# Values of the second attention by one product, a block transposition and a spreading on GpSimd; transposes moved between the scores

**Profile.** The page is one execution under the profiler, slowest core; times in us unless marked ns, Lnnn a source line. Parts: engine busy times, 40 slices in busy tenths (PEclk is TensorE's granted clock), DMA queues, the critical chain, the costliest instruction groups (busy, mean ns, idle before and its releaser), DMA issues. The chain is left out here.

```text
span 1870.4 us, 51593 instructions
## 1 busy us (share of the span) xinstructions
PE 1705.6 (91%) x16594; PEld 1437.6 (77%) x16594; DVE 1436.6 (77%) x5244; ACT 1152.1 (62%) x3345; POOL 946.7 (51%) x1255
## 2 busy tenths in 40 slices
PE   5899999999999999999999994699999999999997
PEld 3777777877777777777777773588888888888886
DVE  4778787787777877877777763689887888888875
ACT  2777777777777776776777772355555545554552
POOL 1766666666666666666666652143333333433322
PEclk8999999999999999999999996799999999999998
DMA  4323223223233232232232321000001100000000
GB/s 163 76 72 81 71 71 77 73 71 79 69 75 75 72 79 67 72 82 65 72 80 69 78 49 32 12 2 19 19 19 25 30 19 19 19 19 18 18 18 19
DMA packets 104442, 100.28 MB, mean 54 GB/s; under 512 B 20673, under 2 KB 70722, under 8 KB 103874
## 3 DMA queue, kind: packets, MB, share of 16 engines
q1 hardware_dynamic: 103392, 96.79, 20.4%
q10 hardware_dynamic: 866, 1.26, 0.2%
HBM read 22.47 MB, written 8.39 MB: 16 GB/s over the span
## 5 line engine op out<-in xcount | busy, mean ns | idle before, releaser
L286 POOL TENSOR_TENSOR qk<-turned_ab,swapped_b 128x512 f32<-128x512 f32 x256 | 327.4, 1279 | 402.0 <-DMA swapped_b<-turned_ab 358.4
L435 DVE SCALAR_TENSOR_TENSOR turned_ab<-qk_p,bqk_sb,turn_sb 128x512 f32<-128x512 f32 x512 | 360.3, 745 | 209.7 <-PE qk_p L534 187.1
L354 ACT ACTIVATE probs<-scores,neg_max 128x256 f32<-128x256 f32 (+1 forms) x1024 | 416.0, 424 | 20.1 <-DVE neg_max L446 19.1
L340 ACT ACTIVATE probs_T<-turned_p 128x768 f32<-128x768 f32 x256 | 208.0, 812 | 233.9 <-PE turned_p L582 233.9
L446 DVE CUSTOM_DVE_ANT_0 scores<-scores,mask_sb 128x256 f32<-128x256 f32 (+1 forms) x1024 | 334.6, 389 | 12.6 <-issue 6.8
L582 PE MATMUL turned_p<-ident,probs 128*128 128x128 f32 x1536 | 222.5, 281 | 56.5 <-ACT heads_T L346 52.2
L1122 PEld LDWEIGHTS down<-w_sb,mid 128*128 128x128 f32 x2048 | 248.3, 192 | 11.6 <-ACT mid L886 1.4
L886 ACT ACTIVATE mid<-up 128x512 f32<-128x512 f32 x256 | 149.5, 607 | 167.1 <-PE up L1113 161.9
L1122 PE MATMUL down<-w_sb,mid 128*128 128x128 f32 x2048 | 250.6, 276 | 1.0 <-DVE acc L968 1.0
L296 POOL TENSOR_SCALAR probs<-probs,inv 128x256 f32<-128x256 f32 x512 | 245.2, 493 | 0.0
L534 PE MATMUL qk_p<-x_hl,w_hl 128*128 128x256 f32 x1536 | 238.6, 291 | 5.1 <-DVE turned_ab L435 5.1
(11 more groups left out here) (116 smaller groups left out, 2740.5 us busy)
## 6 DMA issues: line engine op xcount, KB each, us to landing
swapped_b<-turned_ab SPq DMA_DIRECT2D x1024, 64.0 KB, 2.0
x_in<-in_x SPq DMA_DIRECT2D x32, 128.0 KB, 2.2
x_res<-in_x SPq DMA_DIRECT2D x32, 128.0 KB, 2.3
x<-x_new SPq DMA_DIRECT2D x32, 128.0 KB, 1.9
xb<-x SPq DMA_DIRECT2D x16, 256.0 KB, 3.2
xr<-x SPq DMA_DIRECT2D x16, 256.0 KB, 3.1
out<-fin SPq DMA_DIRECT2D x64, 64.0 KB, 1.8
w_sb<-in_w SPq DMA_DIRECT2D x2, 1024.0 KB, 8.1
```

The costliest lines, as they stand in the source:

```text
L286: pool.tensor_tensor(qk[row.parity][:, side, 2 * j:2 * j + 2, :], turned_ab[n % 4][:, 0, :, :], swapped_b[n % 4][:, :, :], ALU.add).then_i ...
L340: act.activation(probs_T[u % 2][:, :], turned_p[:, 0:2 * KEYS], ACT.Copy).then_inc(probsT_copied, 1)
L354: last = act.activation(probs[u % 4][:, h, at:at + keys], scores[u % 2][:, h, at:at + keys], ACT.Exp, scale=-1.0, bias=neg_max[u % 4][:, t ...
L435: last = dve.scalar_tensor_tensor(out=turned_ab[n % 4][:, :, c, :], in0=part, scalar=bqk_sb[:, col:col + 1], in1=turn_sb[:, side, :, :], o ...
```

**Timings so far.**

| what | before |
|---|---|
| median of the executions | 1869.13 us |
| the profiled execution, device time | 1872.28 us |
| its span in the profile | 1870.4 us |
| TensorE (PE) busy over the span | 1705.6 us, 91% |
| VectorE (DVE) busy over the span | 1436.6 us, 77% |
| ScalarE (ACT) busy | 1152.1 us, 62% |
| GpSimd (POOL) busy | 946.7 us, 51% |
| eight stretches of 30 us from 1300 us, mean of each: PE, DVE, ACT, POOL busy | 28.54, 25.22, 15.38, 10.14 us |
| TensorE's granted clock in these stretches | 1.00 |
| first and last start of the 64 instructions that write `v_x` | 1190.6 us and 1814.9 us |

**Task.**

```python
hn = layernorm(x, ln1_w, ln1_b)
q, k, v = split(hn @ in_proj_w.T + in_proj_b)          # 16 heads of 8
scores = einsum('sbnd,tbnd->bnst', q, k) / sqrt(8)     # causal over s, t < 32
probs = softmax(where(causal, scores, -inf))
attn = einsum('bnst,tbnd->sbnd', probs, v).reshape(s, b, h)
x1 = x + attn @ out_proj_w.T + out_proj_b
hn2 = layernorm(x1, ln2_w, ln2_b)
gates = top-2 of softmax(hn2 @ router_w.T)              # 8 experts
hmid = gelu(einsum('th,ehf->tef', hn2, w1))             # 256 wide
y = einsum('tef,efh->th', hmid * gates, w2)
x = x + layernorm(x1 + y)
```

**Change tried.** The values become one 128 x 512 product of the permuted value columns of `w_in2` with `hnT` (its output has features in the partitions and tokens along the row); VectorE transposes it in blocks of 32 x 32 into `v_T`; GpSimd spreads `v_T` with the mask into `v_x` in one instruction of 128 x 2048 elements, placed in its program after the chain of the next chunk's root. TensorE runs the transposes of `z2` between the second and the third product of scores, and `second(t, 7)` after `first(m, 0)` instead of before the router's product; VectorE runs `router_math(m, 0)` before `gate(t, 7)`. The exponential is split in halves of the chunk's columns.

```diff
-        USES = [(f"s{j}", 0, s_less, 4, j + 1) for j in range(4)]
-        USES += [("t2", -1, hn2_copied, 1, 1), ("logits", -1, route, 11, 2)]
-        USES += [(f"v{j}", 0, v_spread, 4, j + 1) for j in range(4)]
+        USES = [("s0", 0, s_less, 4, 1), ("s1", 0, s_less, 4, 2), ("t2", -1, hn2_copied, 1, 1),
+                ("s2", 0, s_less, 4, 3), ("s3", 0, s_less, 4, 4), ("logits", -1, route, 11, 2), ("v", 0, v_turned, 1, 1)]
         USES += [("t1", 1, hn_copied, 1, 1), ("o", 0, o_copied, 1, 1), ("q", 1, q_spread, 4, 4),
                  ("k", 1, k_spread, 4, 4), ("r", 0, ln2, 4, 1)]
         BANK = {use[0]: i % BANKS for i, use in enumerate(USES)}
...
                     pool.tensor_tensor(root1[:, 5, :], root1[:, 4, :], half_neg[:, :], ALU.pow).then_inc(ln1_root, 1)
                     pool.wait_ge(ln1_root, nxt.count(7, 6))
                     pool.tensor_tensor(root1[:, 6, :], root1[:, 5, :], root1[:, 1, :], ALU.mult).then_inc(ln1_root, 1)
+                if i.exists():
+                    pool.wait_ge(v_turned, i.count(1, 1))
+                    wait(pool, o_ready, i.count(1, 0))
+                    pool.tensor_tensor(v_x[:, :, :].rearrange("p c (g n f) -> p (c g) n f", g=4, n=4),
+                                       v_T[:, :].rearrange("p (a f) -> p a f", f=HD2).unsqueeze(2).to_broadcast([128, 4 * CC, 4, HD2]),
+                                       vm_sb[:, 0:32].rearrange("p (n f) -> p n f", n=4).unsqueeze(1).to_broadcast([128, 4 * CC, 4, HD2]),
+                                       ALU.mult).then_inc(v_spread, 1)
+                if nxt.exists():
                     pool.wait_ge(ln1, nxt.count(3, 3))
                     pool.tensor_tensor(y0[nxt.parity][:, :, :], y0[nxt.parity][:, :, :],
                                        bo2_sb[:, :].unsqueeze(1).to_broadcast([128, CT, D]), ALU.add).then_inc(y0_biased, 1)
...
                         wait(act, r_ready, i.count(1, 0))
                         act.activation(oT[:, :], bank[BANK["o"]][:, :], ACT.Identity, bias=bin_sb[:, 2:3]).then_inc(o_copied, 1)
                     if k == 0 and i.exists():
-                        act.wait_ge(s_less, i.count(4, 4))
-
                         wait(act, p_step, i.count(4, 0))
-                        act.activation(p_exp[:, :, :, :], s_sub[:, :, :, :], ACT.Exp, scale=HD2 ** -0.5).then_inc(p_ready, 1)
+                        for half in range(2):
+                            of = slice(half * CC // 2, (half + 1) * CC // 2)
+                            act.wait_ge(s_less, i.count(4, 2 * half + 2))
+                            act.activation(p_exp[:, of, :, :], s_sub[:, of, :, :], ACT.Exp, scale=HD2 ** -0.5).then_inc(p_ready, 1)
                     if m.exists():
                         gelu(m, k)
                     if k == 5 and nxt.exists():
                         act.wait_ge(t1_ready, nxt.count(1, 1))
-                        wait(act, v2_ready, nxt.count(4, 0))
+                        wait(act, v2_ready, nxt.count(1, 0))
                         act.activation(hnT[:, :], bank[BANK["t1"]][:, :], ACT.Identity, bias=ln_sb[:, 1:2],
                                        scale=ln_sb[:, 0:1]).then_inc(hn_copied, 1)
                     if k >= 5 and nxt.exists():
...
             def less_maxima(i):
-                wait(dve, p_ready, i.count(1, 0))
+                wait(dve, p_ready, i.count(2, 0))
                 for j in range(4):
                     s = bank[BANK[f"s{j}"]][:, :].rearrange("p (a b) -> p a b", b=ROWS)
                     to = smax[:, 4 * j:4 * j + 4, :].rearrange("p c g -> p (c g)")
...
                     if k == 0:
                         if i.exists():
                             less_maxima(i)
+                        if m.exists():
+                            router_math(m, 0)
                         if t.exists():
                             gate(t, 7)
-                        if m.exists():
-                            router_math(m, 0)
                     if k == 0 and nxt.exists():
                         dve.wait_ge(xb_loaded[nxt.parity], nxt.count_of_parity(16, 16))
                         statistics(xb[nxt.parity], st1, mv1, ln1, nxt, 3, 1)
                     if k == 1 and i.exists():
-                        dve.wait_ge(p_ready, i.count(1, 1))
+                        dve.wait_ge(p_ready, i.count(2, 2))
                         dve.tensor_reduce(p_sum[:, :, :].rearrange("p c g -> p (c g)"),
                                           p_exp[:, :, :, :].rearrange("p c g t -> p (c g) t"), AXIS_X, ALU.add).then_inc(p_step, 1)
                         dve.wait_ge(p_step, i.count(4, 1))
...
                         normalise(xb[nxt.parity], mv1, root1[:, 6, :], z1).then_inc(ln1, 1)
                         if nxt.static and nxt.number() == 0:
                             split_w1()
-                    if k == 3 and i.exists():
-                        wait(dve, o_ready, i.count(1, 0))
-                        for j in range(4):
-                            dve.wait_ge(v2_ready, i.count(4, j + 1))
-                            dve.tensor_tensor(v_x[:, 4 * j:4 * j + 4, :], bank[BANK[f"v{j}"]][:, :].rearrange("p (c f) -> p c f", c=4),
-                                              vm_sb[:, :].unsqueeze(1).to_broadcast([128, 4, D]), ALU.mult).then_inc(v_spread, 1)
                     if k == 2 and i.exists():
                         dve.wait_ge(p_step, i.count(4, 3))
                         wait(dve, o_ready, i.count(1, 0))
                         dve.transpose(p_T[:, :, :, :].rearrange("p c g t -> p (c g t)"),
                                       p_exp[:, :, :, :].rearrange("p c g t -> p (c g t)")).then_inc(p_step, 1)
+                        dve.wait_ge(v2_ready, i.count(1, 1))
+                        wait(dve, v_spread, i.count(1, 0))
+                        dve.transpose(v_T[:, :], bank[BANK["v"]][:, :]).then_inc(v_turned, 1)
                     if k == 4 and t.exists():
                         dve.wait_ge(gated, t.count(8, 8))
                         statistics(acc[t.parity], st3, mv3, ln3, t, 4, 1)
...
                     last = pe.transpose(bank[BANK[name]][:, t * 128:(t + 1) * 128], src[:, t, :], id_sb[:, :])
                 last.then_inc(done, 1)
+            def score(i, banks):
+
+                for j in banks:
+                    wait_bank(pe, f"s{j}", i)
+                    b = bank[BANK[f"s{j}"]]
+                    pe.matmul(b[:, :], id_half[:, :], m32_sb[:, :, :], start=True, stop=False, skip_group_check=True)
+                    for n in range(4):
+                        c = 4 * j + n
+                        last = pe.matmul(b[:, n * 128:(n + 1) * 128], q_x[:, c, :, :], k_x[:, c, :, :],
+                                         start=False, stop=True, skip_group_check=True)
+                    last.then_inc(s_ready, 1)
+
             def step(i):
                 nxt, m, t = i + 1, i + -1, i + -2
                 for k in range(8):
...
                         if i.exists():
                             pe.wait_ge(q_spread, i.count(4, 4))
                             pe.wait_ge(k_spread, i.count(4, 4))
-                            for j in range(4):
-                                wait_bank(pe, f"s{j}", i)
-                                b = bank[BANK[f"s{j}"]]
-                                pe.matmul(b[:, :], id_half[:, :], m32_sb[:, :, :], start=True, stop=False, skip_group_check=True)
-                                for n in range(4):
-                                    c = 4 * j + n
-                                    last = pe.matmul(b[:, n * 128:(n + 1) * 128], q_x[:, c, :, :], k_x[:, c, :, :],
-                                                     start=False, stop=True, skip_group_check=True)
-                                last.then_inc(s_ready, 1)
+                            score(i, (0, 1))
                         if m.exists():
                             transposes("t2", z2, lambda: pe.wait_ge(ln2, m.count(4, 4)), t2_ready, m, i)
-                        if t.exists():
-                            second(t, 7)
+                        if i.exists():
+                            score(i, (2, 3))
                         if m.exists():
                             pe.wait_ge(hn2_copied, m.count(1, 1))
                             wait_bank(pe, "logits", i)
...
                             last.then_inc(l_ready, 1)
                     if m.exists():
                         first(m, k)
+                    if k == 0 and t.exists():
+                        second(t, 7)
                     if k == 0 and i.exists():
-                        for j in range(4):
-                            wait_bank(pe, f"v{j}", i)
-                            for n in range(4):
-                                tokens = ROWS * (4 * j + n)
-
-                                for g in range(4):
-                                    last = pe.matmul(bank[BANK[f"v{j}"]][32 * g:32 * g + 32, n * D:(n + 1) * D],
```

(13 more changed lines are left out.)

**After the run.** The edit cost 1.8% of the run time.

The changed kernel takes 1909.34 us (median of four executions, 1887.5 to 1912.25), the kernel before 1870.8 us beside it (four executions): a ratio of 1.0177, 95% interval 1.0098 to 1.0255. The change makes the kernel slower by about 38 us by the medians; the ratio goes by the means of the executions and stands for 33 us, because one of the four of the changed kernel took only 1887.5 us. The forecast was 1880 us, slower, with a range of 1843 to 1908 us: the median lies 1.3 us above that range, the ratio times 1869.13 us (1902 us) inside it.

A forecast was written before the change was run, and what follows sets the result against it. TensorE was taken as the limit, VectorE's fixed order next; the order takes back TensorE's 3.2 us a chunk and more, so 0.7 us a chunk over 15 chunks adds 11 us: 1880 us, range 1843 to 1908 us.

The forecast's parts named there:

- 1.4 us of room: Second part, each chunk: VectorE's accumulation frees the third second-product's PSUM buffer 1.4 us before TensorE uses it.
- What TensorE saves: Second part, value products: one product of about half a microsecond replaces 3.70 us, saving TensorE 3.2 us a chunk.
- The order gives it back: Last expert's accumulation waits 2.6 us, VectorE slips about 2 us; TensorE loses its 3.2 us and 0.5 to 1 us more.
- GpSimd adds little: Spreading of the values: GpSimd gains 5.1 us a chunk but ends near where TensorE needs them, so adds little.
- a slow side: Spreading: VectorE may stretch GpSimd's 5.1 us and hold the value product, up to 2 us a chunk, 1905 us.
- The way to the other side: Softmax starts early enough to cancel the slip; TensorE keeps 1.5 us a chunk, 1845 us; faster by over 0.5%: 0.27.
- The sum: Second part: 0.7 us a chunk lost over 15 chunks, 11 us more, 1880 us; slower by over 0.5%: 0.48.

**Why the prediction was right in direction and too small.**

**What the main cause is.** The change costs about 38 us because two new waits of TensorE outweigh what it saves. The larger is GpSimd's spreading of `v_x`, which holds VectorE's normalisation `y`, and through `z` TensorE: 46 us. With the spreading begun about 3 us earlier, counted to `y`, the changed kernel fell from 1909.34 to 1863.67 us, and with the last expert put back as well from 1875.53 to 1829.78 us. The other is the new place of the last expert's second product: 34 us. With it alone put back the changed kernel fell from 1909.34 to 1875.53 us, and with the spreading earlier as well from 1863.67 to 1829.78 us. With both undone, what is left of the change (one value product, its transposition, the spreading, the scores in pairs and the exponential in halves) gains 42 us (from 1871.36, the kernel before beside these runs, to 1829.78); how much of this each part brings no run shows. The sum is 34 + 46 - 42 = 38 us. The changed order with the values made as before the change took 1904.06 us, 33 us more than the kernel before; there about half of the loss is a longer pause of TensorE inside the product with the values, whose cause is open, so this run shows that the order costs, but not by the same path. The time of the changed kernel itself rests on four executions between 1887.5 and 1912.25 us; the steps down to 1829.78 us do not hang on it.

**The direction: right, but not for the reason given.** The forecast was slower by 11 us from the saving and the order alone, with nothing for GpSimd. These two, with the spreading out of the way of `y`, measure 1863.67 us, 8 us faster than the kernel before. That the change came out slower is due to the hold of 46 us, which the forecast had put at nothing; so the right direction is in part luck.

**What bounds the kernel: right.** The prediction took TensorE as the limit and VectorE's fixed order as the next one, with 1.4 us of room. The changed kernel waits for VectorE twice in a chunk, 2.42 and 2.20 us in one chunk of its trace.

**What TensorE saves: right in kind, wrong in size.** The prediction took the one product as half a microsecond, from the q and k products' 0.49 us a record. Such a product leaves two records: it takes 1.02 us, so the saving is 3.70 - 1.02 = 2.7 us a chunk, not 3.2. Another saving was not foreseen: in the kernel before TensorE paused 1.10 to 1.74 us inside the product with the values in 11 chunks from 1300 to 1800 us, and the changed kernel did so in two.

**The order gives it back: right in kind, too dear.** The prediction let VectorE's accumulation of the last expert slip by 2.6 us and everything behind it by about 2 us, so that TensorE waits for the first expert's accumulation and its saving is gone there. Counted from the first products of q with k, the last expert's accumulation came 2.3 us later than before, the softmax sum 1.7 us and the first expert's accumulation 1.6 us. In the same count TensorE came to use the freed buffer after 20.55 us before (1411.60 to 1432.15) and after 20.76 us in the changed kernel (1387.03 to 1407.79): in this chunk the saving is gone there, and 0.2 us more, where 0.5 to 1 us more was forecast. Over the kernel the order took back 34 of 42 us and not all; the pause that TensorE lost lies behind this place in the chunk and is not in this count.

**GpSimd adds little: the step that failed.** The prediction weighed the spreading by its own length, 5.1 us, and by whether it ends before TensorE needs the values. It took 4.56 us and did end in time (1416.40, needed at 1419.00). But the length is a hold on VectorE: `y` rose from 340 to 1199 ns an instruction on the mean, 3.4 us a chunk, nearly all of it in the first instruction of four (up to 3810 ns; the median stayed at 334 ns), and TensorE waited up to 2.2 us for `z` and then at times ran at the lower clock. With this hold gone the kernel was 46 us faster. The prediction had named a slow side, GpSimd stretched by VectorE and the value product held, for up to 1905 us. That this time is near the measured one is luck: the direction was the other way round, VectorE stretched by GpSimd. `y` does not wait for the spreading by a semaphore, and they share no data; the root that `y` needs from GpSimd was done at 1405.62 us, 7 us before `y` began. They only run at the same time.

The Trainium skill, "SBUF — State Buffer", section "SBUF: two separate sides", says that VectorE and GpSimd share one pair of ports as an exclusive lock, held for a whole instruction, against VectorE's instructions in a two-port mode, or with two SBUF inputs where GpSimd's reads SBUF. The traces agree: in the chunk at 1412.71 us the first of the four `y` lasted 3.78 us and ended 0.09 us after the spreading, and the other three followed at their usual length, while an accumulation that reads PSUM (at 1411.71 us) ran beside the spreading in its usual 1.08 us; and the other way GpSimd's root at 1401.45 took 2.10 us, against 0.28 us on the mean in the kernel before, and ended 0.06 us after VectorE's product of two SBUF tiles that ran beside it (1401.20 to 1403.49 us). In which mode `y` runs no trace shows; that it is such a lock is the Trainium skill's account, and the runs show only that `y` waits when it meets the spreading and not when it doesn't.

**The way to the other side: not taken.** It held that the split exponential and the earlier transposes would start the softmax early enough to cancel the slip. The second half of the exponential ended at 1395.38 us, 2.9 us before VectorE came to the sum; VectorE, not ScalarE, set that start, and the sum came 1.7 us later than before. What the pairs of scores and the halves are worth by themselves no run shows; they are in all kernels that were run except the one before.

**The sum.** Forecast were 0.7 us a chunk; measured were 43.75 - 41.5 = 2.25 us. The hold, 46 us or 3.1 us a chunk, was left out; that the sum missed by no more is because the saving and the order together came out 19 us better than forecast (8 us gained instead of 11 us lost).

**What to carry to other kernels.**

When work moves to GpSimd, look not only at whether it ends in time but at which of VectorE's instructions run beside it, both engines on SBUF: here a spreading of 4.56 us cost 46 us in all, and beginning it some microseconds earlier, on the same engine and at the same length, gave them back. Before an instruction is moved behind another on one engine, follow the in-order engine that waits for its result: filling TensorE's gap in one place made VectorE idle 1.5 us, and everything behind it in VectorE's program was late. A change of several parts that comes out worse is best taken apart as a square of runs: each of the two costs, 34 and 46 us, was the same with the other present and with it undone, and with both undone the same idea was 2.25% faster than the kernel before.

**What was not expected of the hardware.**

- An instruction of VectorE from SBUF to SBUF lasted to the end of one of GpSimd's with which it shares no data and no semaphore: `y` at 1199 ns on the mean against 340 ns, one of four at up to 3810 ns, and 390 ns on the mean where the two barely met.
- TensorE paused inside a run of like products with nothing that the trace shows as awaited, 1.10 to 1.74 us a chunk with 64 value products a chunk in the program, and 2.02 to 2.75 us with those products and the order alone changed (both from 1300 to 1800 us); with one value product in none to three of 12 chunks there. The queue that carries instructions moved 1.46 MB in 89 packets in the two kernels with 64 products and 0.69 MB in 42 packets in the others:

```profile
q8 instruction: 89, 1.46, 0.3%
```

```profile
q8 instruction: 42, 0.69, 0.2%
```

The first is the page of the kernel before, the second that of after (packets, MB, share of 16 engines). The Trainium skill, "Runtime: NRT & Kernel Launch", section "Instruction fetch mechanics", says that instructions are fetched in blocks of 16 KiB; both lines agree with that size (1.46 MB over 89 packets is 16.4 KB). That the pauses are such fetches is not shown by a run.

- Behind like waits of TensorE the granted clock fell to the lower level at one time and not at another: behind a wait of 2.23 us for `z` (to 1675.17 us) the products of q and k took 3.30 us and the granted clock was 0.68 to 0.75 in the stretches from 1675 to 1681 us; behind one of 2.20 us (to 1418.42 us) they took 1.98 us and it stayed at 1.00.
